# Graph layers' small products made of split halves, with one more operation on VectorE for each half of the features

## The edit

From the second batch on, the features are kept as feat_hi (float32r, written by ScalarE) and feat_lo (float32r), and the weights as wg_hi and wg_lo, split once in the first period. A product of `linear` is three float32r passes for each tile instead of one float32 product. VectorE makes feat_lo from the bank that ScalarE read: max(bank, 0) - feat_hi, one operation of 128x512 for each half and layer. `linear` of layer 0 waits for feat_lo before its first pass; in layer 1 only the third passes do. For the second and third batch ScalarE makes the second half of the layer 1 features at k = 8, not 9. w2 now lies where wg_lo does, and is loaded when the last `linear` is done. The first batch stays float32.

```diff
+        feat_hi = nc.alloc_sbuf_tensor_at("feat_hi", [P, T], F32R, offset=at[0])
         feat = place("feat", [P, T])
...
         agg_lo = place("agg_lo", [P, T], F32R)
+        feat_lo = nc.alloc_sbuf_tensor_at("feat_lo", [P, T], F32R, offset=at[0])
         weights_in = place("weights_in", [P, T])
...
-        w2 = place("w2", [P, 2, D])
+        wg_hi = place("wg_hi", [P, 2, H], F32R)
+        w2 = nc.alloc_sbuf_tensor_at("w2", [P, 2, D], F32, offset=at[0])
+        wg_lo = place("wg_lo", [P, 2, H], F32R)
...
+        def rests(g, which, c):
+
+            return g.count(2 * NC, which * NC + c + 1 - 2 * NC)
...
+            sp.wait_ge(y_ps, 2 * NC * B)
+            sp.dma_start(w2[:, :, :], w2_t).then_inc(w2_in, 16)
             sp.wait_ge(agg_done, NC * B)
...
-                act.activation(half(feat, c), small[c][:, :], ACT.Relu).then_inc(feat0, 1)
+                act.activation(half(features_of(g), c), small[c][:, :], ACT.Relu).then_inc(feat0, 1)
...
-                act.activation(half(feat, c), acc[c][:, :], ACT.Relu).then_inc(feat1, 1)
+                act.activation(half(features_of(g), c), acc[c][:, :], ACT.Relu).then_inc(feat1, 1)
...
                         if k == 8:
-                            if back is not None:
-                                second_features(front, 1)
-                        if k == 9 and back is None:
                             second_features(front, 1)
...
+            def feature_rest(g, which, c):
+
+                dve.wait_ge((feat0, feat1)[which], g.count(NC, c + 1))
+                dve.scalar_tensor_tensor(out=half(feat_lo, c), in0=(small, acc)[which][c][:, :], scalar=0.0,
+                                         in1=half(feat_hi, c).bitcast(F32), op0=ALU.max,
+                                         op1=ALU.subtract).then_inc(feat_lo_set, 1)
...
+                split(wg[:, :, :], wg_hi[:, :, :], wg_lo[:, :, :], wg_hi_set, 1, wg_split)
...
                     if lstm is not None:
                         states(lstm, k)
+                    if k == 0 and front is not None:
+                        feature_rest(front, 0, 0)
+                        feature_rest(front, 0, 1)
...
+                    if front is not None and k == (6 if early else 7):
+                        feature_rest(front, 1, 0)
+                    if front is not None and k == 8:
+                        feature_rest(front, 1, 1)
...
-                if which == 0:
-                    pe.wait_ge(feat0, g.count(NC, c + 1))
-                else:
+                if which == 1:
                     pe.wait_ge(feat1, g.count(NC, c + 1))
                     pe.wait_ge(y_summed, g.count(2 * NC, c + 1))
-                for i in range(TPC):
-                    n = c * TPC + i
-                    last = pe.matmul(small[c][:, i * P:(i + 1) * P], feat[:, n * P:(n + 1) * P], wg[:, which, :],
-                                     start=True, stop=True)
+                tiles = [(n, small[c][:, n % TPC * P:(n % TPC + 1) * P]) for n in range(c * TPC, (c + 1) * TPC)]
+                if is_first(g):
...
+                pe.wait_ge(wg_split, 1)
+                if which == 0:
+                    pe.wait_ge(feat_lo_set, rests(g, which, c))
+
+                for n, out_tile in tiles:
+                    pe.matmul(out_tile, feat_hi[:, n * P:(n + 1) * P], wg_hi[:, which, :], start=n == c * TPC, stop=False)
+                    pe.matmul(out_tile, feat_hi[:, n * P:(n + 1) * P], wg_lo[:, which, :], start=False, stop=False)
+                pe.wait_ge(feat_lo_set, rests(g, which, c))
+                for n, out_tile in tiles:
+                    last = pe.matmul(out_tile, feat_lo[:, n * P:(n + 1) * P], wg_hi[:, which, :], start=False,
+                                     stop=n == (c + 1) * TPC - 1)
                 last.then_inc(y_ps, 1)
```

More of the change, by code:

```diff
@@ L73, in kept @@
         return [r for r in self.runs if all(r % q != e for q, e in later)]
-FIRST_CONSTS, CONSTS, CONSTS_SET = 3, 15, 4
+FIRST_CONSTS, CONSTS, CONSTS_SET = 3, 14, 4
 FIRST_ROWS = 6
@@ L270, in program @@
             (wg[:, 1, :], wg1), (bg[:, 1, :], bg1.broadcast_to([P, H])),
-            (w1_stage, w1_t), (w2[:, :, :], w2_t), (bias_in[:, 0, :], bih_t), (bias_in[:, 1, :], bhh_t),
+            (w1_stage, w1_t), (bias_in[:, 0, :], bih_t), (bias_in[:, 1, :], bhh_t),
             (bn1[:, 0, :], b1_t), (bn1[:, 1, :], g1_t), (bn1[:, 2, :], be1_t),
@@ L292, in hid_bank, with is_first, features_of @@
             return (small + small if front is None else acc + [gate_ps[FORGET], small[0]])[n]
+        def is_first(g):
+            return g.loop is None and g.base == 0
+        def features_of(g):
+            return feat if is_first(g) else feat_hi
+        def rests(g, which, c):
+            return g.count(2 * NC, which * NC + c + 1 - 2 * NC)
         def is_last(g):
@@ L322, in program @@
         blocks_masked = sem("blocks_masked")
+        feat_lo_set, wg_hi_set, wg_split, w2_in = sem("feat_lo_set"), sem("wg_hi_set"), sem("wg_split"), sem("w2_in")
         w_hi_ready, w_lo_ready = sem("w_hi_ready"), sem("w_lo_ready")
@@ L1014, in linear @@
             def linear(g, which, c):
-                if which == 0:
-                    pe.wait_ge(feat0, g.count(NC, c + 1))
-                else:
+                if which == 1:
                     pe.wait_ge(feat1, g.count(NC, c + 1))
                     pe.wait_ge(y_summed, g.count(2 * NC, c + 1))
-                for i in range(TPC):
-                    n = c * TPC + i
-                    last = pe.matmul(small[c][:, i * P:(i + 1) * P], feat[:, n * P:(n + 1) * P], wg[:, which, :],
-                                     start=True, stop=True)
+                tiles = [(n, small[c][:, n % TPC * P:(n % TPC + 1) * P]) for n in range(c * TPC, (c + 1) * TPC)]
+                if is_first(g):
+                    pe.wait_ge((feat0, feat1)[which], c + 1)
+                    for n, out_tile in tiles:
+                        last = pe.matmul(out_tile, feat[:, n * P:(n + 1) * P], wg[:, which, :], start=True, stop=True)
+                    last.then_inc(y_ps, 1)
+                    return
+                pe.wait_ge(wg_split, 1)
[5 more added lines that the diff above has]
+                pe.wait_ge(feat_lo_set, rests(g, which, c))
+                for n, out_tile in tiles:
+                    last = pe.matmul(out_tile, feat_lo[:, n * P:(n + 1) * P], wg_hi[:, which, :], start=False,
+                                     stop=n == (c + 1) * TPC - 1)
                 last.then_inc(y_ps, 1)
@@ L1059, in bank_free @@
                     pe.wait_ge(feat1, g.count(NC, c + 1))
+                    if not is_first(g):
+                        pe.wait_ge(feat_lo_set, rests(g, 1, c))
                     wait_past(pe, hid_set, g.count(4, c + 1 - 3 * 4))
@@ L1154, in hidden @@
                 elif n < 2:
-                    pe.wait_ge(feat1, front.count(NC, n + 1))
+                    pe.wait_ge(feat_lo_set, rests(front, 1, n))
                 elif n == 2:
@@ L1272, in _ @@
             stay_awake(4)
+            pe.wait_ge(w2_in, 16)
             for n in range(B * NC):
```

## The computation

```python
h = relu(layernorm(x))
h = relu(adj @ (h @ Wg0 + bg0))          # layer 0 of the graph weights
h = relu(adj @ (h @ Wg1 + bg1))          # layer 1
for p in 1, 2, 3, 4:                     # windows of p rows through an LSTM of 128 units
    h[last row of each window] = lstm_last(p, windows of h)
x = x + h
h = relu(layernorm(x))
agg = A_hat @ h                          # adj + I, scaled by roots of its degrees
out = batchnorm(relu(batchnorm(agg @ W1.T + b1)) @ W2.T + b2)   # over all batches
x = x + out
```

## Where the time went without the edit

| what | value |
|---|---|
| time, median of 3 | 700.66 us (699.5 to 701.57) |
| time of the profiled execution | 700.8 us, span 698.7 us |
| granted TensorE clock, mean | 0.987 |
| TensorE busy | 663.5 us (95%) |
| VectorE busy | 503.4 us (72%) |
| ScalarE busy | 332.9 us (48%) |
| float32 passes of `linear` (L1023) | 256, for 128 products |

### Profiler output for the unedited kernel

The page is one execution under the profiler, slowest core; times in us unless marked ns, Lnnn a source line. Parts: engine busy times, 40 slices in busy tenths (PEclk is TensorE's granted clock), DMA queues, the critical chain, the costliest instruction groups (busy, mean ns, idle before and its releaser), DMA issues.

```text
span 698.7 us, 11776 instructions
## 1 busy us (share of the span) xinstructions
PE 663.5 (95%) x3828; PEld 577.9 (83%) x3828; DVE 503.4 (72%) x1342; ACT 332.9 (48%) x739; POOL 41.8 (6%) x53
## 2 busy tenths in 40 slices
PE   8898997989999999999999999999999999999976
PEld 7677886878898889889999899889988989887435
DVE  5878577478478767877677767876786577777685
ACT  4765435444444535454445445354435454532826
POOL 4011010011001100101001100110010001010000
PEclk9999999899999999999999999999999999999997
DMA  8940000000000100000000100010000000002406
GB/s 317 379 166 1 1 1 0 1 1 1 1 0 1 61 2 1 1 31 31 0 0 0 60 0 0 0 61 0 1 1 1 0 1 1 1 1 66 175 1 240
DMA packets 14426, 28.15 MB, mean 40 GB/s; under 512 B 2352, under 2 KB 3248, under 8 KB 14384
## 3 DMA queue, kind: packets, MB, share of 16 engines
q1 hardware_dynamic: 13952, 27.42, 10.5%
q10 hardware_dynamic: 432, 0.20, 0.1%
HBM read 19.22 MB, written 8.39 MB: 40 GB/s over the span
## 4 chain that ended last, share of the span: by engine, by line
PE 75%; DVE 11%; issue 7%; ACT 3%; POOL 0%; DVEq 0%; POOLq 0%; ACTq 0%
PE bank L1045 12%; PE bank L1030 12%; PE bank L1031 11%; PE bank L962 11%; PE bank L964 11%; PE bank L963 11%; PE bank L992 3%; PE bank L1023 2%; DVE rec L721 1%; ACT cell_tanh L499 1%; ACT gate L494 1%; PE bank L1039 1%; DVE cell L710 1%; DVE cell L707 1%; DVE state_hi L621 1%
## 5 line engine op out<-in xcount | busy, mean ns | idle before, releaser
L494 ACT ACTIVATE gate<-bank,bias 128x258 f32<-128x258 f32 (+1 forms) x392 | 171.3, 505 | 204.7 <-PE bank L964 203.8
L962 PE MATMUL bank<-state_hi,wih_hi 128*128 128x258 f32 (+1 forms) x392 | 121.6, 310 | 6.3 <-DVE state_lo L623 5.8
L963 PE MATMUL bank<-state_lo,wih_hi 128*128 128x258 f32 (+1 forms) x392 | 118.4, 302 | 0.0
L964 PE MATMUL bank<-state_hi,wih_lo 128*128 128x258 f32 (+1 forms) x392 | 118.2, 302 | 0.0
L1030 PE MATMUL bank<-adj_hi,y_hi 128*128 128x512 f32 x240 | 96.9, 404 | 4.3 <-DVE y_hi L621 3.1
L1031 PE MATMUL bank<-adj_lo,y_hi 128*128 128x512 f32 x240 | 96.4, 402 | 0.0
L721 DVE TENSOR_TENSOR rec<-gate,cell_tanh 128x258 f32<-128x258 f32 (+1 forms) x104 | 48.8, 470 | 54.5 <-ACT cell_tanh L499 54.5
L499 ACT ACTIVATE cell_tanh<-cell 128x258 f32<-128x258 f32 (+1 forms) x112 | 50.4, 450 | 71.7 <-DVE cell L710 49.3
L962 PEld LDWEIGHTS bank<-state_hi,wih_hi 128*128 128x128 f32 x392 | 74.5, 190 | 11.8 <-DVE state_lo L623 8.3
L963 PEld LDWEIGHTS bank<-state_lo,wih_hi 128*128 128x128 f32 x392 | 74.8, 191 | 2.6
L964 PEld LDWEIGHTS bank<-state_hi,wih_lo 128*128 128x128 f32 x392 | 74.7, 191 | 0.0
(11 more groups left out here) (162 smaller groups left out, 1164.6 us busy)
## 6 DMA issues: line engine op xcount, KB each, us to landing
hidden_scratch<-hb SPq DMA_DIRECT2D x16, 256.0 KB, 2.0
hidden<-hidden_scratch SPq DMA_DIRECT2D x4, 1024.0 KB, 9.4
out_dram<-xa SPq DMA_DIRECT2D x16, 256.0 KB, 2.0
xa<-adj_t_dram SPq DMA_DIRECT2D x7, 512.0 KB, 8.8
xa<-x_dram SPq DMA_DIRECT2D x7, 512.0 KB, 6.7
rows_over_f<-adj_rows_dram SPq DMA_DIRECT2D x4, 512.0 KB, 5.7
gate<-adj_rows_dram SPq DMA_DIRECT2D x2, 512.0 KB, 9.4
xa<-x_dram SPq DMA_DIRECT2D x2, 256.0 KB, 3.1
```

The source lines that it names most:

```text
L494: act.activation(gate[:, q, st.own], gate_ps[q][:, 0:n], ACT.Tanh if q == CELL else ACT.Sigmoid, bias=bias[:, (st.p - 1) * GATES + q:(st.p ...
L962: pe.matmul(bank, a_hi, b_hi, start=first, stop=False)
L963: pe.matmul(bank, a_hi, b_lo, start=False, stop=False)
L964: return pe.matmul(bank, a_lo, b_hi, start=False, stop=last)
```

## A guess before measuring

The prediction took TensorE, busy 95% of the span, to bound the kernel. It summed 700.7 + 12.7 (narrow passes) + 1.3 (second and third batch) = 714.7 us and predicted 714.5 us, range 705 to 721.

## Measured

Run time went up by 2.8%.

The changed kernel took 720.69 us (median of 4 runs, 719.42 to 721.0) against 700.58 us before: ratio 1.0279, 95% interval 1.0264 to 1.0294, so 20.1 us slower. The profiled execution took 721.0 us.

A forecast was written before the change was run, and what follows sets the result against it.

The forecast's parts named there:

- Narrow passes cost as much as float32 ones: In linear on TensorE: 0.112 us a narrow pass, 24 for 16, 0.91 us more a pair, 12.7 us for 14 pairs.
- a narrow pass ends before the next weights are in place: On TensorE, read from the identity term: a narrow pass costs 0.35 - 0.23 = 0.12 us, as the next weights come later.
- The rests are hidden in the steady stage: VectorE's first-layer rests, about 0.68 us each, fit between state_lo, ended near 416.2, and the linear products at 417.87.
- The second and third batch at a net of 1.3 us: In these batches, linear's waits for VectorE less the gain from ScalarE's earlier features: net 1.3 us more.
- two waits of 2.5 us: In the second and third batch linear waits for VectorE's whole first step, perhaps 2.5 us each.
- The 3 us from ScalarE's earlier features: In the second and third batch, earlier second features give some 3 us back, from waits on feat of 6.2 us.
- The rival of fast narrow passes: In linear, narrow passes keep 0.06 us spacing, 1.44 us against 1.78; 14 pairs give 4.8 us back, 696 us; faster: 0.13.

## Afterwards

### Why the prediction had the direction right and its size short

**The forecast** was 714.5 us in a range of 705 to 721, slower with a chance of 0.81. The time is 720.69 us: slower, inside the range at its very top, with a loss of 20.1 us for 14.

**The main cause, shown in two halves.** First, TensorE makes 24 passes in place of 16 for each pair of linear calls, at the same 0.11 us a pass. With float32 products put back and all of VectorE's work and its order kept, the kernel took 707.64 us, 13.1 less (11.1 to 15.2 by its single executions). Second, in the second and third batch's periods TensorE waits 3.7 and 2.1 us for VectorE's rests (the low halves of the features, one more operation for each half) and then runs on half the clock. With only these rests moved ahead of the LSTM's step 0 the kernel took 710.58 us, 10.1 less. With both edits it took 701.61 us, 1.0013 of the kernel before.

**Narrow passes cost as much as float32 ones: right.** The prediction took 0.112 us a pass, from what an identity product adds between wide ones, and 0.91 us more a pair, 12.7 us in all. The chain shows 2.63 us a pair against 1.78, 0.85 us, so 14 x 0.85 = 11.9 us of TensorE's time; the wide pass behind a pair adds another 0.05 (0.21 against 0.16). On the kernel's time the split passes cost 9.0 us (with the rests early) to 13.1 us (with them late). Where the two differ from 11.9 is read from the traces and was not tested by itself. In the steady periods two pairs add 1.7 us, but the period grows by 1.43: the kernel before waits there once for VectorE's sum, and two wide passes start 0.48 us apart instead of 0.23, which is gone in the changed kernel:

```profile
384.56 0.39 PE L964 MATMUL bank<-agg_hi,w_lo 128*128 128x512 f32 x1
385.04 0.50 PE L962 MATMUL bank<-agg_hi,w_hi 128*128 128x512 f32 x1
```

In the second and third batch's periods the extra passes of layer 1 fill a wait of TensorE and cost nothing by themselves: from the first of them to the next step it is 3.51 us before and after. Against that, split passes bring slow stretches of their own: with the rests early TensorE was granted 0.66 of its clock from 87 to 92 us, and 1.00 in the same place with float32 products.

**The reason given, that a narrow pass ends before the next weights are in place: it agrees with the runs.** With two of the three passes cut to 64 columns, four in a row still took 0.45 us and the kernel 720.14 us in one execution; the weight loads came evenly each 0.11 us, while the passes started 0.08 and 0.14 us apart. That rules out the columns; another fixed cost of a pass and its load was not tested. The Trainium skill, "TensorE: Matmul & The Clock Gate", section "LDWEIGHTS (loading the stationary operand)", puts the time of a weight load in nanoseconds at its columns over 1.2. For 128 columns that is an estimated 107 ns, and the 0.11 us from load to load in this trace agrees. The split passes are cheaper by the column (512 of them come each 0.23 us, and each 0.43 in float32), but the number of loads went up by half.

**The rests are hidden in the steady stage: right.** After the third batch no linear call waits for one. With all 28 of them made, but float32 products and the early order, the kernel was 1.2 us slower than before.

**The second and third batch at a net of 1.3 us: this step failed.** The terms given, two waits of 2.5 us and some 3 us back, make 2 us and not 1.3. The waits came as 3.7 and 2.1 us, 5.8 in all. The 3 us from ScalarE's earlier features did not come back: the two waits of 1.46 us for these features are gone (the 6.2 us read for them counts the weight loads' records of the same waits too), but TensorE waits for state_lo just behind instead, 1.56 us with float32 products, and products and wait take 3.51 us as before.

What the forecast left out is the clock. From 40 to 49 us the engine was busy 4.22 us, 3.71 us of the rest in that wait, and from 49 to 56 us it was granted 0.51 of its clock, each narrow pass 0.21 us. It was granted 0.55 to 0.61 at 120 to 127, 134 to 138 and 171 to 175 us. Together these stretches lose 9.9 us, where the kernel before loses 3.3 us, 6.6 us less; late in the span it is the kernel before that loses 1.7 us more. The forecast had nothing for the clock.

The measured cost of the late rests is 6.0 us with float32 products and 10.1 us with split ones, against the 1.3 us forecast. With float32 products two of the four executions took 705.22 and 705.74 us at a mean clock of 0.991, and two took 709.55 and 709.63 at 0.982, so not every execution has all of the slow stretches. When the first wait was filled with useless products, the linear calls started no sooner, yet the clock stayed full and the period fell from 73.1 to 70.0 us. The third batch's wait was not filled. From its traces, with the rests early the linear calls start 2.3 us sooner in the period, and from there to the next product that waits for VectorE it is 8.35 us instead of 11.49. So of that period's 5.6 us some 2.3 are the wait and 3.1 the clock, which is read and not tested. The Trainium skill, "TensorE: Matmul & The Clock Gate", section "What's actually happening", says that the throttled clock is the default and that activity releases it; this trace agrees, 1.00 from 49 to 56 us with the wait filled and 0.51 with it empty.

**The rival of fast narrow passes**, 0.06 us each and 696 us, did not come. A spacing of 0.06 us, as behind an identity pass, was seen only behind the first pass of each pair: the later ones take 0.11 each.

### What to carry to other kernels

Count weight loads, not columns, before a float32 product is split: at 128 columns a split pass takes as long as a float32 one, so three for two loses half again. With wide passes the rows point the other way. The kernel before has a few float32 products of 512 columns:

```profile
107.71 1.02 PE L1168 MATMUL bank<-spread,ones 128*128 128x512 f32 x2
108.57 1.03 PE L992 MATMUL bank<-ident,norm 128*128 128x128 f32 x8
```

Their two passes take 0.43 us each, 0.86 together, where three float32r passes of 512 columns take 3 x 0.23 = 0.70. No run split such a product, and the operation that makes the low half would have to be paid too. When a new operation is put on an engine that feeds TensorE, look at the one or two stages where the consumer stands close behind, and put it ahead of the producer's long chain. Price an idle gap of TensorE at the clock that may fall behind it, too.

### What was not expected of the hardware

The gap's echo was dearer than the gap. In the second batch's period 3.7 us of idling cost 2.4 us as a wait, since the later wait for y_hi shrank from 1.18 us to 0.48, and 3.1 us more as half clock behind it. More idle time did not always mean less clock: behind the second batch's layer 1 products TensorE waited 0.71 us with split passes and was granted 0.66 from 87 to 92 us, and with float32 ones it waited 1.56 us and kept 1.00. A 64-column and a 128-column pass in turn hold the chain 0.08 and 0.14 us, which together is what two equal passes of 0.11 take: the time of one pass moved to the other, and the weight loads kept their even 0.11.
